# Edge scores: VectorE on pairs of groups, node terms turned once per eight groups, a spare product on TensorE

### What is the reference?

```python
xn = layernorm(x)                                # 2500 nodes, 512 features
h_e, h_r = xn @ W_e[h], xn @ W_r[h]              # 8 heads of 64
diff = h_r[dst] - h_r[src]                       # for each of 80000 edges, sorted by dst
score = s_src + s_dst + diff . a_dif + |diff| . a_abs + (h_r[src] * h_r[dst]) . a_prd
alpha = leaky_relu(score, 0.2)
att = softmax of alpha over the edges of one source node
out = segment_sum(att * h_e[dst], src)           # then a mixer, an FFN with top-1 experts, residuals
```

### Which lines change?

VectorE makes one one-hot of 512 columns for two groups, and products of 512 columns that hold two groups, half of the four chunks in each of two turns; products are written over the magnitudes. ScalarE copies the 8 node terms of each group to a buffer of eight groups (128 columns), and TensorE turns that buffer once in eight groups; it is stored as a fifth part of the scores by 8 extra stores. The two products against the identity are gone, and each group gets a product of the identity with 64 columns whose result nobody reads. A gather now waits for ScalarE's copy of the node terms of the group six before, no longer for its sums on TensorE. The sums come two turns later. The softmax stage reads the fifth part into the buffer of the second, once that is added, and makes one addition more.

```diff
@@ -986,7 +986,10 @@
 
     ident, row, col = const["ident"], const["row"], const["col"]
     BUFS, RING, TURN = 3, 6, 12
-    ID_GROUPS, ID_SETS = 3, 4
+    ID_GROUPS, ID_SETS = 4, 3
+    PAIRS, MARKS, SET = 4, 2, P // (GROUP * HEADS)
+    FILL = 64
+    assert GROUPS % SET == 0 and SET % 2 == 0
     TURNS = GROUPS // TURN
     assert TURNS * TURN == GROUPS and GROUP == 2 and ID_GROUPS * ID_SETS == TURN
     HALF = EW // 2
@@ -1005,10 +1008,11 @@
 
         rows = [sb(f"rows_v{q}", [P, GROUP, EW]) for q in range(RING)]
         ids = [sb(f"edge_ids{s}", [L, ID_GROUPS * GE], BF16) for s in range(ID_SETS)]
-        onehot_t = sbs("source_onehot_t", [L, GROUP, P], BF16)
-        w, w_abs = rows, sbs("w_abs", [P, KF, GE])
-        z = sbs("z", [P, KF, GE])
-        score = sbs("score", [P, GE])
+        onehot_t = [sb(f"source_onehot_t{m}", [L, 2, GROUP, P], BF16) for m in range(MARKS)]
+        w, w_abs = rows, [sb(f"w_abs{m}", [P, KF, 2, GE]) for m in range(PAIRS)]
+        z = w_abs
+        terms = [sb(f"edge_terms{m}", [P, HEADS, SET * GROUP]) for m in range(2)]
+        score = sbs("score", [P, GE + P])
         corner, head_weight = vectors["corner"], vectors["head_weight"]
         ps_w = ps("ps_w", [P, KF, GE])
         ps_u = [ps(f"ps_u{j}", [P, 2, 512]) for j in range(GROUP)]
@@ -1022,8 +1026,15 @@
         z_set, summed = sem("z_set"), sem("summed")
         differed = sem("differed")
         score_kept = sem("score_kept")
+        collected = sem("terms_collected")
         gathered = [sem(f"gathered{h}") for h in range(RING)]
         score_out = [sem(f"score_out{h}") for h in range(BUFS)]
+        def ends_set(n):
+            return n % SET == SET - 1
+
+        def stores_before(n):
+            return sum(KF + (HEADS if ends_set(m) else 0) for m in range(n % BUFS, n, BUFS))
+
         block = ctx.enter_context(nc.Block())
 
         @block.sync
@@ -1039,16 +1050,20 @@
                 sp.wait_ge(score_kept, n + 1)
                 for c in range(KF):
                     sp.dma_start(scores[c * HEADS:(c + 1) * HEADS, n * GE:(n + 1) * GE],
-                                 score[n % BUFS][c * STRIP:c * STRIP + HEADS, :]).then_inc(score_out[n % BUFS], 16)
+                                 score[n % BUFS][c * STRIP:c * STRIP + HEADS, 0:GE]).then_inc(score_out[n % BUFS], 16)
+                if ends_set(n):
+                    for h in range(HEADS):
+                        sp.dma_start(scores[KF * HEADS + h, (n + 1 - SET) * GE:(n + 1) * GE].rearrange("(t e) -> t e", e=P),
+                                     score[n % BUFS][h * SET * GROUP:(h + 1) * SET * GROUP, GE:GE + P]).then_inc(score_out[n % BUFS], 16)
             for h in range(BUFS):
-                sp.wait_ge(score_out[h], GROUPS // BUFS * (16 * KF))
+                sp.wait_ge(score_out[h], 16 * stores_before(GROUPS + h))
 
         @block.gpsimd
         def _(pool):
             for n in range(GROUPS):
                 q = n % RING
                 if n >= RING:
-                    pool.wait_ge(summed, n - RING + 1)
+                    pool.wait_ge(collected, n - RING + 1)
                 for j in range(GROUP):
                     tile = n * GROUP + j
                     nc.gpsimd.indirect_dma_start(rows[q][:, j, :], None, tab_v,
@@ -1058,10 +1073,11 @@
         def _(dve):
             v = nc.vector
             def locate(n, q, turn):
-                at_least(dve, ids_in[q // ID_GROUPS], turn * 16 + 16)
-                at_least(dve, expanded, (n - BUFS + 1) * GROUP)
-                x = q % ID_GROUPS * GE
-                v.tensor_scalar(onehot_t[q % BUFS][:, :, :].rearrange("p j e -> p (j e)"), ids[q // ID_GROUPS][:, x:x + GE], col[0:L, 0:1], None, ALU.is_equal).then_inc(located, 1)
+                if n % 2 == 0:
+                    at_least(dve, ids_in[q // ID_GROUPS], turn * 16 + 16)
+                    at_least(dve, expanded, (n - 2 * MARKS + 2) * GROUP)
+                    x = q % ID_GROUPS * GE
+                    v.tensor_scalar(onehot_t[n // 2 % MARKS][:, :, :, :].rearrange("p i j e -> p (i j e)"), ids[q // ID_GROUPS][:, x:x + 2 * GE], col[0:L, 0:1], None, ALU.is_equal).then_inc(located, 1)
 
             def differ(n, q, turn, j):
                 if j == 0:
@@ -1077,14 +1093,14 @@
                 differ(n, q, turn, 1)
 
             def multiply(n, q, turn):
-                h = q % BUFS
-                at_least(dve, abs_set, n + 1)
-                at_least(dve, summed, n - BUFS + 1)
-                for c in range(KF):
-                    ins = v.scalar_tensor_tensor(z[h][:, c, :], w_abs[h][:, c, :], corner[:, c:c + 1], w_abs[h][:, c, :], ALU.subtract, ALU.mult)
+                h = n // 2 % PAIRS
+                at_least(dve, abs_set, n // 2 * 2 + 2)
+                for c in range(n % 2 * KF // 2, (n % 2 + 1) * KF // 2):
+                    both = w_abs[h][:, c, :, :].rearrange("p i e -> p (i e)")
+                    ins = v.scalar_tensor_tensor(both, both, corner[:, c:c + 1], both, ALU.subtract, ALU.mult)
                 ins.then_inc(z_set, 1)
 
-            in_turns(TURNS, ((2, differ_first), (2, differ_second), (4, multiply), (0, locate)), TURN)
+            in_turns(TURNS, ((2, differ_first), (2, differ_second), (5, multiply), (0, locate)), TURN)
 
         @block.tensor
         def _(pe):
@@ -1094,12 +1110,12 @@
 
             def expand(n, q, j, b):
 
-                at_least(pe, located, n + 1)
+                at_least(pe, located, n // 2 + 1)
                 at_least(pe, differed, n * GROUP + j - 1)
                 for half in range(2):
                     for part in range(PARTS):
                         rows_of_part = parts[:, DS(b, 1), part, half * HALF:(half + 1) * HALF].rearrange("p o c -> p (o c)")
-                        ins = nc.tensor.matmul(ps_u[j][:, half, 0:HALF], onehot_t[q % BUFS][:, j, :], rows_of_part, start=part == 0, stop=part == PARTS - 1)
+                        ins = nc.tensor.matmul(ps_u[j][:, half, 0:HALF], onehot_t[n // 2 % MARKS][:, n % 2, j, :], rows_of_part, start=part == 0, stop=part == PARTS - 1)
                 ins.then_inc(expanded, 1)
 
             def expand_first(n, q, turn):
@@ -1118,18 +1134,19 @@
                 ins.then_inc(turned, 1)
 
             def add_heads(n, q, turn):
-                h = q % BUFS
-                at_least(pe, z_set, n + 1)
+                h = n // 2 % PAIRS
+                at_least(pe, z_set, n // 2 * 2 + 2)
                 at_least(pe, score_kept, n - 1)
+                nc.tensor.matmul(ps_heads[q % 2][:, GE + P:GE + P + FILL], ident[:, :], z[h][:, 0, n % 2, 0:FILL], start=True, stop=True)
                 for c in range(KF):
                     strip = ps_heads[q % 2][c * STRIP:(c + 1) * STRIP, 0:GE]
-                    ins = nc.tensor.matmul(strip, head_weight[:, c, :], z[h][:, c, :], start=True, stop=True)
-                for j in range(GROUP):
-                    strip = ps_heads[q % 2][j * STRIP:j * STRIP + HEADS, j * P:(j + 1) * P]
-                    ins = nc.tensor.matmul(strip, w[q % RING][:, j, F:EW], ident[:, :], start=False, stop=True, skip_group_check=True)
+                    ins = nc.tensor.matmul(strip, head_weight[:, c, :], z[h][:, c, n % 2, :], start=True, stop=True)
+                if ends_set(n):
+                    at_least(pe, collected, n + 1)
+                    ins = nc.tensor.transpose(ps_heads[q % 2][:, GE:GE + P], terms[n // SET % 2][:, :, :].rearrange("p h t -> p (h t)"), ident[:, :])
                 ins.then_inc(summed, 1)
 
-            in_turns(TURNS, ((2, expand_first), (2, expand_second), (5, add_heads), (3, transpose)), TURN)
+            in_turns(TURNS, ((2, expand_first), (2, expand_second), (7, add_heads), (3, transpose)), TURN)
 
         @block.scalar
         def _(act):
@@ -1137,21 +1154,27 @@
 
             def fetch_ids(n, q, turn):
                 if q % ID_GROUPS == 0:
-                    at_least(act, located, n - TURN + ID_GROUPS)
+                    at_least(act, located, (n - TURN + ID_GROUPS) // 2)
                     act.dma_start(ids[q // ID_GROUPS][:, :], local_ids[DS(n, ID_GROUPS), :].rearrange("g x -> (g x)").partition_broadcast(L)).then_inc(ids_in[q // ID_GROUPS], 16)
 
             def magnitudes(n, q, turn):
-                h = q % BUFS
+                h = n // 2 % PAIRS
                 at_least(act, turned, n + 1)
-                at_least(act, z_set, n - BUFS + 1)
-                sc.activation(w_abs[h][:, :, :], ps_w[:, :, :], ACT.Abs).then_inc(abs_set, 1)
+                at_least(act, summed, (n // 2 - PAIRS + 1) * 2)
+                sc.activation(w_abs[h][:, :, n % 2, :], ps_w[:, :, :], ACT.Abs).then_inc(abs_set, 1)
+
+            def collect(n, q, turn):
+                at_least(act, summed, (n // SET - 1) * SET)
+                t = n % SET * GROUP
+                sc.copy(terms[n // SET % 2][:, :, t:t + GROUP].rearrange("p h t -> p t h"), w[q % RING][:, :, F:EW]).then_inc(collected, 1)
 
             def keep_scores(n, q, turn):
```

(20 more changed lines are left out.)

### What does the profiler show before the change?

One profiled execution on the slowest core, in us unless ns is written; L12 is line 12 of the kernel. 1 busy time (PEld: TensorE's weight loads), 2 busy tenths in 40 slices (PEclk: granted clock), 3 DMA queues, 4 the chain that ended last, 5 costly groups with the idle time before them and its releaser, 6 DMA issues. The chain is left out here.

```text
span 2915.6 us, 51750 instructions
## 1 busy us (share of the span) xinstructions
PE 2534.3 (87%) x16298; PEld 1647.0 (56%) x16298; DVE 2326.0 (80%) x4733; ACT 696.9 (24%) x1316; POOL 1513.9 (52%) x1568
## 2 busy tenths in 40 slices
PE   3799988699999999999999039999999999968898
PEld 3566553477777777777776025545455455556443
DVE  6667833599999999999999978888888888874222
ACT  1233320144444444444443010000000000024221
POOL 2233300366666666666664027777777777721244
PEclk7899999799999999999999569999999999989999
DMA  4112222877777787777776327777777777754443
GB/s 142 36 60 63 63 98 72 161 200 204 204 204 202 201 206 203 204 201 204 204 203 159 151 64 210 210 211 210 210 210 211 210 210 211 210 158 135 131 127 92
DMA packets 183718, 485.76 MB, mean 167 GB/s; under 512 B 39614, under 2 KB 71694, under 8 KB 182566
## 3 DMA queue, kind: packets, MB, share of 16 engines
q0 software_dynamic: 117200, 384.69, 49.5%
q1 hardware_dynamic: 48324, 71.73, 8.0%
q10 hardware_dynamic: 17938, 26.03, 2.8%
HBM read 437.29 MB, written 46.97 MB: 166 GB/s over the span
## 5 line engine op out<-in xcount | busy, mean ns | idle before, releaser
L1054 POOL DMA_INDIRECT rows_v<-target_rows,edge_dst x672 | 665.7, 991 | 522.8 <-PE ps_heads L1129 309.6
L1355 PE MATMUL ps_sum<-messages,node_onehot 128*125 128x512 f32 x1344 | 745.5, 645 | 83.8 <-DVE messages L1331 78.9
L1310 POOL DMA_INDIRECT rows_e<-message_rows,edge_dst x672 | 635.3, 945 | 343.9 <-issue 199.5
L1084 DVE SCALAR_TENSOR_TENSOR z<-w_abs,corner 128x256 f32<-128x256 f32 x1344 | 560.0, 479 | 1.3 <-ACT w_abs L1147 1.3
L1102 PE MATMUL ps_u<-edge_space,source_onehot_t 125*128 x4032 | 507.7, 276 | 34.2 <-DVE rows_v L1070 22.7
L1147 ACT ACTIVATE w_abs<-ps_w 128x1024 f32<-128x1024 f32 x336 | 344.0, 1024 | 697.5 <-PE ps_w L1117 697.5
L1331 DVE TENSOR_TENSOR messages<-rows_e,ps_beside 128x1024 f32<-128x1024 f32 x336 | 409.7, 1219 | 108.7 <-DMA rows_e<-message_rows,edge_dst 104.8
L1070 DVE TENSOR_TENSOR rows_v<-rows_v,ps_u 128x520 f32<-128x520 f32 x672 | 437.6, 693 | 48.1 <-DMA rows_v<-target_rows,edge_dst 33.2
L1102 PEld LDWEIGHTS ps_u<-edge_space,source_onehot_t 125*128 125x128 bf16 x4032 | 394.4, 98 | 88.4 <-issue 36.2
L1356 PEld LDWEIGHTS ps_den<-edge_space,node_onehot 128*125 128x125 f32 x1344 | 255.6, 190 | 330.7 <-issue 330.7
L1117 PE MATMUL ps_w<-ident,rows_v 128*128 128x128 f32 x2688 | 369.5, 281 | 0.0
(11 more groups left out here) (402 smaller groups left out, 2510.5 us busy)
## 6 DMA issues: line engine op xcount, KB each, us to landing
scores<-score SPq DMA_DIRECT2D x1344, 8.0 KB
edge_ids<-local_ids ACTq DMA_DIRECT2D x112, 187.5 KB
edge_space<-in_L_ffn_w_dram SPq DMA_DIRECT2D x24, 512.0 KB, 4.1
rows_v<-target_rows,edge_dst POOLq DMA_INDIRECT x672
rows_e<-message_rows,edge_dst POOLq DMA_INDIRECT x672, 3.7
source_parts<-edge_space SPq DMA_DIRECT2D x20, 380.9 KB
edge_space<-source_parts SPq DMA_DIRECT2D x4, 1904.3 KB
edge_space<-scores SPq DMA_DIRECT2D x2, 2688.0 KB, 24.3
```

The costliest lines, as they stand in the source:

```text
L1054: nc.gpsimd.indirect_dma_start(rows[q][:, j, :], None, tab_v, bass.IndirectOffsetOnAxis(ap=edge["dst"][:, tile:tile + 1], axis=0)).then_in ...
L1084: ins = v.scalar_tensor_tensor(z[h][:, c, :], w_abs[h][:, c, :], corner[:, c:c + 1], w_abs[h][:, c, :], ALU.subtract, ALU.mult)
L1310: nc.gpsimd.indirect_dma_start(rows[q][:, j, :], None, tab_e, bass.IndirectOffsetOnAxis(ap=edge["dst"][:, tile:tile + 1], axis=0)).then_in ...
L1355: nc.tensor.matmul(ps_sum[h][:, :], onehot[h][:, j, :], messages[h][:, j, :], start=j == 0, stop=j == GROUP - 1)
```

### What were the times without the change?

| | |
|---|---|
| time, median of 3 runs | 2911.62 us |
| the profiled execution's own time | 2917.38 us |
| its span in the profile | 2915.6 us |
| PE, DVE, ACT, POOL busy, share of the span | 87%, 80%, 24%, 52% |
| between 1200 and 1300 us: PE, PEld, DVE, ACT, POOL busy | 100.00, 74.87, 98.54, 41.05, 63.32 us |
| the same stretch: granted PE clock, DMA share, GB/s | 1.00, 0.79, 205 |
| starts of two successive `differ` steps (DVE, L1070) | 1500.54 and 1503.67 us |
| z, 128x256 on DVE (L1084): each, and busy in all | 479 ns, 560.0 us (x1344) |
| one-hot, 125x256 on DVE (L1064), each | 282 ns |
| gathers on POOL (L1054): each, and idle before one for "issue" | 991 ns, 0.30 us |
| parts of the scores read back, 2688.0 KB each: issue to landing | 24.3 us |

### Faster or slower?

About level: a run takes 0.35% more time than it did.

The changed kernel takes 2923.09 us against 2912.98 us for the kernel before, medians of 8 runs each: a ratio of 1.0035, 95% interval 1.0025 to 1.0046. It is 10 us slower where 17 us of gain were forecast.

What follows compares the result with a forecast made beforehand. TensorE was taken to bound scoring, its group falling from 3.13 to 3.03 us: 336 x 0.10 = 34 us gained, less 12 (softmax stage) and 5 (deeper pipeline, last stores), net 17, giving 2895 us, between 2850 and 2927.

Steps and rivals of the forecast that it cites:

- TensorE sets the pace: Scoring stage: TensorE fills each 3.13 us group without idle time; VectorE, about 3.0 falling to about 2.7, saves mostly slack.
- What the node terms free: TensorE, each scoring group: removing the two node-term products gives back 0.32 us.
- The spare product: TensorE, each scoring group: two passes, each with a full 128-column f32 load, put at 0.2 us.
- Turning eight groups' terms: TensorE, scoring stage: turning the collected node terms once in eight groups adds about 0.02 us a group.
- The costs: Softmax stage 12 us (addition 5.75, wait some 6); two turns deeper pipeline and eight last stores about 5 us.
- the forecast wait of 6 us: Softmax stage: VectorE waits some 6 us for the fifth part, landing in about 18 us, two additions covering 11.5.
- The clock: TensorE in scoring: it stays full, so its clock was expected to hold at 1.00.
- The one at 2929 us: TensorE in scoring: spare product costs as much as node terms did, leaving 17 us of costs; slower overall had 0.22.
- The one at 2830 us: Scoring: spare product hides nearly whole, VectorE bounds at 2.8 us a group, time nears 2830; no separate chance given.

### Why was the prediction wrong?

**The cause.** The change is 10 us slower because the spare product takes back nearly all the time that the node terms free on TensorE, which sets the pace, and the rest of the change then costs more than what is left. Without the spare product the changed kernel took 2865.63 us instead of 2923.09: its price is 57 us. In that form the change gains 46 us over the kernel before. The swap alone (node terms out, spare product in, nothing else) gained 10 us, 2902.29 against 2912.78.

**TensorE sets the pace: right.** The prediction read this from a difference that began 0.94 us after each expansion and from the last one's wait of 0.24 us, against a VectorE that looked 98.54% busy. In the changed kernel VectorE's waits for the expansion grew from 0.2 to 86.8 us in the scoring stage; with VectorE's pairing undone they were 0.5 us and the time was 2922.79 us, the same. Pairing was worth nothing while TensorE needed 3.10 us and VectorE, unpaired, 2.99 (its group in the kernel before with the node terms taken out and nothing in their place, where TensorE waited for it).

**What the node terms free: the step that failed.** The prediction put what the node terms free at 0.32 us, the time between the start of the node terms and the start of the turning. But the sums then need 0.57 us until the turning starts, where they needed 0.45 until the node terms did. With the node terms and the spare product both gone a group's steps are 1.43 + 0.57 + 0.93 = 2.93 us, so the node terms were worth 3.13 - 2.93 = 0.20 us. The 0.12 us too many are 40 us over 336 groups, more than the whole forecast gain.
No weight is loaded for 0.41 us ahead of the turning's load, where the kernel before paused 0.22 us there. The same 0.41 us stands ahead of whichever full-width load comes next behind the sums: the turning's, once in eight groups that of the collected terms (1202.89 us), and at the end of scoring that of the spare product (1593.35 us). So the pause goes with the sums and is not the turning's own. Why the load sits still there no run took apart.

**The spare product: nearly right.** It was put at 0.2 us and cost 3.10 - 2.93 = 0.17 us; its own stretch is 0.26 us, 0.09 of it taken from the end of the expansion. Gain less price is 0.03 us instead of the 0.12 forecast. Turning eight groups' terms costs 0.10 us once in eight groups, 0.013 each, where some 0.02 were forecast. From its first steady expansion to the last one the changed kernel needs 1583.01 - 557.59 = 1025.4 us for 330 groups, 3.107 each, against 1590.36 - 554.28 = 1036.1 for 331, 3.130 each: 0.023 x 336 is 8 us of gain where the prediction had 34.
The Trainium skill, in "TensorE: Matmul & The Clock Gate", section "LDWEIGHTS (loading the stationary operand)", has a load take its columns divided by 1.2 in ns, whatever rows it has; for the two loads of 128 columns in the spare product that makes an estimate of 213 ns. By that rule the two loads would fill most of the 0.26 us from the start of the spare product to the start of the sums. The trace neither shows nor refutes it: its records of these loads last 190 ns each on average, longer than the rule's 107, but overlap, two within 0.30 us.

**The costs: 17 us forecast, 12 seen in the trace.** The extra addition takes 5.76 us; the forecast wait of 6 us for its data did not come, since the part landed in 9.5 us where 18 were assumed, within the 11.7 us of two other additions. From the last expansion to the softmax stage the change takes 18.8 us instead of 12.7, 6 us more (5 forecast). Of these 2 come before ScalarE's last copy (two turns more) and 4 behind it, where SyncE still has eight stores to issue, 3.54 us. Without the fifth part's return the kernel took 2915.94 us.

**What stays open.** 8 us gained, 6 and 6 lost, make +4 to +5 us at the first messages (1734.91 against 1730.18), while the medians are 10 us apart. Some 2 us more come later in the profiled executions, in stages that the change does not touch. Runs of one kernel lie up to 8 us apart, and the profiled execution of the kernel before was 4 us above its median, so the last 5 us are not settled.

**The clock was never at stake.** The forecast that it would hold was right, but it was also 1.00 from 560 to 1540 us without the spare product (2865.63 us) and without the node terms (2872.27 us, TensorE waiting for VectorE in every group). In this kernel the spare product bought nothing.

**The rivals.** The one at 2929 us, in which the spare product costs as much as the node terms did, came nearest: 0.17 us against 0.20. The one at 2830 us, in which the product hides nearly whole, was out of reach: with no such product at all TensorE still needs 2.93 us a group and the kernel took 2865.63 us. Nor does its sum follow from the 2.8 us of VectorE that it names, which would give 2912 - 336 x 0.33 + 17 = 2818.

### What carries over to other kernels?

When two engines both look full, ask which one starts early and waits: the start of the dependent operation against the start of its producer tells it, and an engine that is only a tenth of a microsecond behind hides all its slack. The time between two starts on TensorE is not what removing the first operation gives back; the step ahead of it may last longer against its new neighbour (here 0.57 us instead of 0.45). Look at the pauses between weight loads on both sides, and take the removal's worth from the whole group. Price a product meant to keep the clock up like any other on the engine that sets the pace, and try the kernel without it first.

### What did the hardware show that was not expected?

- After sums into 32-column strips, the next load of 128 columns began only after 0.41 us without any load, whether a spare product stood ahead of the sums or not. With the small node terms between the sums and that load the pause ahead of it was 0.22 us.
- A f32 product of 64 columns, two passes with a full load each, took 0.26 us from its start to the start of the next, 0.13 us a pass, against 0.93 / 8 = 0.12 us for one turning step of 128 columns: half the columns made a pass no cheaper.
- Twice the columns in one VectorE operation raised its duration from 479 to 749 ns for the products and from 282 to 415 ns for the one-hots; that saving was real, and worth nothing where it stood.
- With the spare product gone the core moved 219 GB/s between 1200 and 1300 us instead of 207: as soon as TensorE's group got shorter the gathers kept up.
